# Second hop's table in rows of 128 words instead of 65 in a graph network's kernel

**Trace summary.** How to read it: one execution, slowest core, us unless ns; L and a number is a source line. 1 busy time by engine, 2 the same in 40 slices (tenths; PEclk the granted TensorE clock), 3 DMA queues, 4 the chain that set the end, 5 groups by cost and what they waited for, 6 DMA issues and landing times. The chain is left out here.

```text
span 14085.6 us, 337885 instructions
## 1 busy us (share of the span) xinstructions
PE 9890.3 (70%) x81849; PEld 8558.1 (61%) x82552; DVE 9661.8 (69%) x39557; ACT 4801.4 (34%) x8979; POOL 6248.3 (44%) x6544
## 2 busy tenths in 40 slices
PE   2511555555555554799999999688888888888884
PEld 1311444444444443699999998577777767766663
DVE  7999666666666664455555555455599975559998
ACT  1300333333333332577777777544400012220000
POOL 0211777777777776323222232000077730007774
PEclk9755666666666665899999999899999999999997
DMA  4350333333333333344444443366677787863335
GB/s 143 96 158 8 61 62 61 61 61 61 61 62 61 61 62 45 87 116 115 115 115 115 116 115 110 108 192 191 186 204 204 205 137 95 94 92 103 102 103 89
DMA packets 1900254, 1490.56 MB, mean 106 GB/s; under 512 B 593919, under 2 KB 1704191, under 8 KB 1900023
## 3 DMA queue, kind: packets, MB, share of 16 engines
q1 hardware_dynamic: 1530231, 768.12, 22.2%
q0 software_dynamic: 313472, 683.21, 21.9%
q10 hardware_dynamic: 56448, 37.89, 0.9%
HBM read 866.89 MB, written 621.66 MB: 106 GB/s over the span
## 5 line engine op out<-in xcount | busy, mean ns | idle before, releaser
L719 POOL DMA_INDIRECT rec<-edge_dr,ixr x3328 | 3157.1, 949 | 1316.2 <-issue 893.5
L823 PE MATMUL ps<-ident_b,hot_d 128*128 128x128 bf16 x3328 | 447.6, 279 | 2078.4 <-DVE dup L769 2074.2
L1098 POOL DMA_INDIRECT big_a<-row_dr,wix x960 | 907.2, 945 | 2160.4 <-PE ps_e L1228 2132.1
L798 ACT ACTIVATE turned<-ps 128x1024 bf16<-128x1024 bf16 x832 | 851.2, 1023 | 2970.8 <-PE ps L825 2885.6
L823 PEld LDWEIGHTS ps<-ident_b,hot_d 128*128 128x128 bf16 x3328 | 252.6, 119 | 2277.2 <-DVE dup L769 2211.3
L1571 POOL DMA_INDIRECT big_a<-hop_dr,j_wix x960 | 954.4, 994 | 1513.8 <-issue 1332.5
L1571 POOL DMA_INDIRECT big_a<-hop_dr,g_wix x960 | 922.1, 961 | 1497.1 <-DVE g_wix L1578 1160.5
L840 PE MATMUL ps<-big_a,turned 128*128 x9984 | 1404.4, 294 | 0.0
L1633 PE MATMUL g_ps<-big_a,g_hot 128*128 128x128 f32 x7680 | 1104.5, 288 | 170.3 <-DVE g_hot L1592 96.4
L1635 PE MATMUL j_ps<-j_hot,big_a 128*65 128x128 f32 x7680 | 1038.8, 279 | 253.9 <-DVE j_hot L1592 143.0
L1592 DVE TENSOR_SCALAR j_hot<-iota_n,f_rel,f_w 128x128 f32<-128x128 f32 x3840 | 1168.7, 377 | 17.3 <-PE j_ps L1635 16.4
(11 more groups left out here) (330 smaller groups left out, 22443.6 us busy)
## 6 DMA issues: line engine op xcount, KB each, us to landing
row_dr<-rows SPq DMA_DIRECT2D x832, 260.0 KB
hop_dr<-big_a SPq DMA_DIRECT2D x832, 256.0 KB, 2.4
hop_dr<-big_a SPq DMA_DIRECT2D x832, 130.0 KB, 9.9
big_a<-p_dr SPq DMA_DIRECT2D x960, 96.0 KB, 1.9
ring<-in_edges SPq DMA_DIRECT2D x202, 320.0 KB, 3.4
rec<-edge_dr,ixr POOLq DMA_INDIRECT x3328
edge_dr<-ring SPq DMA_DIRECT2D x101, 320.0 KB, 3.8
big_a<-row_dr,wix POOLq DMA_INDIRECT x960
```

The lines of the kernel that those rows point to most:

```text
L719: pool.indirect_dma_start(rec[:, r, t, :], None, edge_dr, bass.IndirectOffsetOnAxis(ap=ixr[:, r, t:t + 1], axis=0)).then_inc(s_rec[r], 16)
L798: act.activation(turned_sb[:, r % 2, :, :], turned_ps[r % 2], ACT.Copy).then_inc(s_cp, 1)
L823: pe.transpose(turned_ps[u][:, 0, t * P:(t + 1) * P], hot[:, u, t, :], ident_b[:, :])
L1098: pool.indirect_dma_start(gat[:, r, :, :].rearrange("p t w -> p (t w)"), None, row_dr, bass.IndirectOffsetOnAxis(ap=wix[:, r:r + 1], axis= ...
```

**Old kernel.**

| | before |
|---|---|
| median of 3 runs | 14088.57 us |
| profiled execution | 14087.23 us |
| its span | 14085.6 us |
| busy PE / VectorE / ScalarE / GpSimd | 70% / 69% / 34% / 44% |
| DMA bytes, mean rate | 1490.56 MB, 106 GB/s |
| first to last product, f | 9049.0 to 10188.4 us |
| first to last product, g | 10208.4 to 11463.2 us |
| first to last product, i | 11468.5 to 12638.5 us |
| first to last product, j | 12663.1 to 13931.2 us |

**Computes.**

```python
for hop in range(NHOP):                       # NHOP = 2
    W, b, fc, bf = params[hop]                # W: 128 x 64
    h = x @ W
    agg, deg = (h, ones)
    for _ in range(hop + 1):
        agg = _spmm(row, col, edge_attr, agg, n)   # segment_sum(val[:, None] * v[col], row)
        deg = _spmm(row, col, edge_attr, deg, n)
    ...
    y = jnp.where(deg > 0, agg / safe_deg, 0.0) + b
    outs.append(_adaptive_enc(y, fc, bf))
```

**Patch.** The second table gets rows of 128 words. Stage i copies and stores all 128 columns of its products; stage j gathers whole rows and its weight load takes columns 63 to 127 of each. The ring of gathered rows in `gathered` has 128 words a row for both hops (`FO` is 64).

```diff
-    hop2_dr = nc.dram_tensor("hop2_dr", [SLOTS + P, FO + 1], f32).ap()
+    hop2_dr = nc.dram_tensor("hop2_dr", [SLOTS + P, 2 * FO], f32).ap()
...
-                for table, words in ((row_dr, ROW), (hop1_dr, 2 * FO), (hop2_dr, FO + 1)):
+                for table, words in ((row_dr, ROW), (hop1_dr, 2 * FO), (hop2_dr, 2 * FO)):
...
-        def gathered(name, table, width, into, by_rows):
+        def gathered(name, table, first, width, into, by_rows):
...
-                gat = from_tail(0, AHEAD * R * width).rearrange("p (k t w) -> p k t w", k=AHEAD, t=R)
+                gat = from_tail(0, AHEAD * R * 2 * FO).rearrange("p (k t w) -> p k t w", k=AHEAD, t=R)
...
-                                rows = gat[:, r % AHEAD, t, :]
+                                rows = gat[:, r % AHEAD, t, first:first + width]
...
-        gathered("g", hop1_dr, 2 * FO, sums1, True)
-        spread("i", hop2_dr, sums1[:, :, 1:2 * FO + 1], FO - 1, FO + 1)
+        gathered("g", hop1_dr, 0, 2 * FO, sums1, True)
+        spread("i", hop2_dr, sums1[:, :, 1:2 * FO + 1], 0, 2 * FO)
...
-        gathered("j", hop2_dr, FO + 1, turned2, False)
+        gathered("j", hop2_dr, FO - 1, FO + 1, turned2, False)
```

**Outcome.** The edit hardly moved the run time (-0.19%).

| | before | after |
|---|---|---|
| median | 14086.07 us (19 runs) | 14058.31 us (19 runs) |
| lowest to highest | 14077.44 to 14091.58 | 14052.28 to 14063.97 |
| ratio, 95% interval | | 0.9981 (0.9974 to 0.9988) |
| span of the profiled execution | 14085.6 us | 14058.8 us |
| i, first to last product | 1170.0 us | 1148.0 us |

The kernel is 27.8 us faster, 0.19%. The two spans differ by 26.8 us: 22.0 in i, 5.2 between i and j, 0.5 in j and 0.4 behind j, less the 1.2 us by which i starts later (rounding leaves 0.1).

A forecast was written before the change was run, and what follows sets the result against it. The second expansion was taken as paced by a ring of PE, ScalarE copy and store, held up by short-row stores. 14088.6 - 30.6 (pace) - 5.6 (drain) + 3 (source) = 14055.4, so 14055 us, range 14038 to 14072.

The forecast's parts named there:

- The wait for stores: Second expansion: short 260-byte rows make the store's landing block the copy and the copy block the products; 376.1 us of ScalarE waits.
- The pace of the expansion and the sum: Second expansion with whole rows keeps the first expansion's pace, 1139.4 us against 1170.0: minus 30.6 us; total 14055 us.
- the outcome within 0.2%: Whole kernel: time ends within 0.2% of before; chance 0.29.
- a gain over 0.2%: Whole kernel: faster by over 0.2%; chance 0.66.
- The term for the source: Second expansion: its unchanged source may explain PE being 3.9 us busier than in the first's first half; 3 us off the gain.
- The longer copy: Second expansion: ScalarE's copy grows from about 385 to 597 ns a chunk, carried without loss as in the first expansion.
- The drain: Behind the second expansion: last stores drain sooner, the next stage's first DVE wait falling from 10.6 to 5.0: minus 5.6 us.
- The gather: Gather behind the second expansion, about 1270 us: reads twice the bytes but stays unchanged, as the first gather already does so.
- The feared slowing of VectorE's one-hot work: Second gather: fuller DMA traffic shifts GpSimd against VectorE, 79.7 us more, 14135 us in all; slower had chance 0.05.

**Why the prediction was right, and where a step of it missed.**

**Main cause.** The kernel became 27.8 us faster (14086.07 to 14058.31 us) because the second expansion's stores no longer hold up its copies. At the old pitch of 260 bytes the store queue itself was the limit: a packet took 33.4 ns of its DMA engine on average, stores landed in 9.9 us, and 376.1 us of ScalarE's idle time ended with one. With the same 260-byte pieces laid into 512-byte rows, and the copy as short as before, a packet took 17.7 ns, the landing was 2.2 us, no wait for a store was left, and the stage went from 1170.0 to 1096.4 us. With 16 buffers instead of 8 at the old pitch the kernel took 14093.01 us against 14092.94, and SyncE was issuing stores nearly without a pause: the limit was the queue's throughput, not the depth of the ring.

**The wait for stores: right in kind, wrong in its reason.** The prediction had the store's landing block the copy and the copy block PE, and those waits went. But it put them down to the shortness of the rows. Pieces just as short landed in 2.2 us once they lay 512 bytes apart, so it was the pitch.

**The pace of the expansion and the sum: close, and partly by luck.** The prediction took the first expansion, the same loop on 128-word rows, as the measure, and expected 14055 us, a gain of 33.2 us; the stage was to fall by 30.6 us less 3. It fell by 22.0, the gain is 27.8, and the total is 14058.3, inside the range of 14038 to 14072. The gain is 0.19%: the outcome within 0.2% came, which had a chance of 0.29, and not a gain over 0.2%, which had 0.66.

**The term for the source: mis-sized.** 3 us were taken off the gain because the second expansion reads its node rows from another source, at another pitch in SBUF. When it read the first expansion's source, it took 1136.8 us instead of 1148.0 (one run): the term is 11.2 us. The 3 us were read from PE's busy time, where the cost does not show: in the kernel after, a product costs PE 281 ns on average in either expansion, and the second has more idle time. The trace had a hint that was not read: the weight-load sequencer's address operations take 55 ns in the second expansion and 46 in the first.

**The longer copy, expected to cost nothing: wrong.** The prediction said that the first expansion carries its 597 ns copy without loss. That stage has no counterpart with a short copy, so it could not show the price. With 65 columns copied and whole rows stored the stage took 1126.5 us, so the wider copy (597 ns against 390) costs 21.5 us. With the stores at half the bytes too it took 1096.4, so the traffic of whole rows costs 30.1. The change therefore won 73.6 us by the pitch and gave back 51.6, which leaves the 22.0. The forecast came near because the stage taken as the measure copies and stores rows of the same width, and so presumably carries the same two prices; the first expansion was not run with shorter ones. How the doubled store traffic slows PE's chain is not settled: no copy waited for a store, but PE waited 108.1 us for copies where it had waited 49.3. The two runs behind the 30.1 us store into different tables, but 508-byte pieces into the one and whole rows into the other took 1146.5 and 1148.0 us.

**The drain: right.** 5.6 us were expected, and the stretch from the last product to the next stage's first one-hot shrank by 5.2 us.

**The gather: right.** It was to stay as it is, and it took 1267.6 us against 1268.1, at 200 GB/s instead of 102. The feared slowing of VectorE's one-hot work under the fuller DMA traffic (14135 us in all) did not come: that work took 1163.2 us against 1168.7.

**What about the pitch is slow.** Pieces of 260 bytes that begin at byte 252 of a 512-byte row land in 2.2 us, pieces of 508 bytes that begin at byte 4 in 2.4, and gapless rows of 320 bytes (80 words, the stage then at 1103.3 us) in 2.1. So neither a short piece, nor a start off a round address, nor gapless packing is slow by itself. Left over is what only the 65-word rows have: two rows meet at an address that is not a multiple of 64 bytes (260 is not even one of 8), and a piece ends at one. That neighbouring rows, written at about the same time, then write to one unit of memory in turn fits all four, but it is not shown; the size of that unit, which lies somewhere between 8 and 64 bytes if so, was not tried. Nor was a piece that ends off a multiple of 64 bytes with no neighbour behind it, which is the rival. The packet times speak for the meeting: at the old pitch 15 of 16 rows end off such a multiple, but the median packet took 19 ns, as in the 512-byte rows, and only about one in six took over 40 ns, with half of all packet time.

The Trainium skill, "DMA: Bandwidth & Descriptors", section "Specifications", asks for 512 bytes or more for line rate and says that below this the engine does read-modify-write. These runs agree in that short packets move fewer bytes in their time (260 / 17.7 = 14.7 bytes per ns, against 19.6 for 512 bytes, 26.1 ns each). But a step at 512 bytes does not show (508-byte packets took 26.5 ns), and by that rule alone the 260-byte pieces would be as slow in 512-byte rows as at their own pitch, and they were not: the measurement decides.

**What to carry to other kernels.**

When rows of an odd length go to DRAM from many partitions at once, try a pitch that is the next multiple of 64 bytes before padding it to a full 512: here 80 words won 74.8 us over the kernel before (14009.85 against 14084.66 us) and 128 words 27.8, since every column added is also copied and stored. A pitch between 65 and 80 words was not tried. And when a sister stage serves as the measure for a change, ask which of the change's own costs it already pays: it can give nearly the right total and hide that most of the gain is handed back.

**What the runs showed of the hardware beyond that.**

- SyncE's issue of a store is no fixed cost. It takes 372 ns with a free queue and had a median of 1068 ns when the stores were slow. With it the time from issue to landing hardly moved between 8 and 16 buffers (9.9 and 10.1 us).
- At one and the same length of 260 bytes, the pitch changed few packets but by much: the median stayed at 19 ns, and about one in six went over 40 ns at the 260-byte pitch, against fewer than one in a thousand at 512.
- Doubling a gather's bytes (1040 to 2048 contiguous bytes for each partition and step) cost the gather stage nothing, 1268.1 to 1267.6 us, while doubling a store's bytes cost the expansion 30.1 us with no wait for a store in sight.
- A source with a block pitch of 129 words, read from one word in, took PE's sequencer 55 ns an address operation, and one of 128 words 46 ns; with the change of source went 11.2 us of a stage of 1148.0.
